# Rotary attention: how its first tiles are gathered, cleared and normalised

### What does this kernel compute?

```python
def _layernorm(x, axis=-1, eps=1e-05):
    m = jnp.mean(x, axis=axis, keepdims=True)
    v = jnp.var(x, axis=axis, keepdims=True)
    return (x - m) / jnp.sqrt(v + eps)

def _L1_attn_ref(x, qkv_w, qkv_b, proj_w, proj_b):     # 12 heads of 16
    ...
    qkv = (x @ qkv_w.T + qkv_b).reshape(B, S, 3, NUM_HEADS, HEAD_DIM)
    q, k, v = (qkv[:, :, 0], qkv[:, :, 1], qkv[:, :, 2])
    q = _rope(q).transpose(0, 2, 1, 3)
    k = _rope(k).transpose(0, 2, 1, 3)
    v = v.transpose(0, 2, 1, 3)
    scores = jnp.einsum('bhqd,bhkd->bhqk', q, k) / math.sqrt(HEAD_DIM)
    weights = jax.nn.softmax(scores, axis=-1)
    context = jnp.einsum('bhqk,bhkd->bhqd', weights, v)
    context = context.transpose(0, 2, 1, 3).reshape(B, S, H)
    return context @ proj_w.T + proj_b

h = h + _L0_ffn_ref(_layernorm(h, axis=-1), ...)       # its rows are gathered by token
h = h + _L1_attn_ref(_layernorm(h, axis=-1), ...)
h = h + _L1_ffn_ref(_layernorm(h, axis=-1), ...)
```

### What was edited?

The ring of gathered rows has eight buffers in place of four. Six gathers are issued first, and the rest two tiles ahead of their adding. The zeros and ones in `QK` and `V` are written by VectorE, not by GpSimd. GpSimd's stages get lags smaller by two, which leaves them as they were to each other, and a new order: `divide`, `normalise`, `rotate`, `take`, `add_rows`, where it was `add_rows`, `take`, `divide`, `normalise`, `rotate`. ScalarE takes one square root of a constant at its start. SyncE issues the fetch of the row of ones and of the later weights when 12 tiles have been added. The stages of TensorE and VectorE keep their order.

```diff
+RING_ROWS = 8
...
-        OT = sb("o_t", [P, 2, 3, P])
+        OT, early = sb("o_t", [P, 2, 3, P]), sb("early", [P, 1])
...
-        taken = [k.landing(f"rows_taken{n}") for n in range(4)]
+        taken = [k.landing(f"rows_taken{n}") for n in range(RING_ROWS)]
+        warm_ready = k.count("a_warm_ready")
...
             def _(sp):
+                sp.wait_ge(rows_added.sem, rows_added.after(T - 4))
                 then.ones(sp)
                 for tag in ("f1", "a2", "f2"):
                     k.fetch(sp, tag)
...
                 def take(t):
-                    if t >= 4:
-
-                        pool.wait_ge(rows_added.sem, rows_added.after(t - 3))
-                    pool.indirect_dma_start(out=k.taken[:, t % 4, :], out_offset=None, in_=k.dram["routed_y"],
-                                            in_offset=bass.IndirectOffsetOnAxis(ap=k.token_row[:, t:t + 1], axis=0)).then_inc(taken[t % 4].sem, 16)
+                    n = t % RING_ROWS
+                    if t >= RING_ROWS:
+
+                        pool.wait_ge(rows_added.sem, rows_added.after(t - RING_ROWS + 1))
+                    pool.indirect_dma_start(out=k.taken[:, n, :], out_offset=None, in_=k.dram["routed_y"],
+                                            in_offset=bass.IndirectOffsetOnAxis(ap=k.token_row[:, t:t + 1], axis=0)).then_inc(taken[n].sem, 16)
...
-                for t in range(4):
+                for t in range(6):
                     take(t)
-                pool.memset(QK[:, :, :], 0.0)
-                pool.memset(V[:, :, 1:HEADS, 16:HP], 0.0)
-                pool.memset(V[:, :, 0, 17:HP], 0.0)
-
-                pool.memset(V[:, :, 0, 16:17], 1.0).then_inc(zeros_ready.sem, 1)
-
-                pool.wait_ge(zeros_ready.sem, zeros_ready.after(1))
...
                 def rotate(t):
                     pool.wait_ge(turned_in.sem, turned_in.after(t + 1))
+                    if t == 0:
+                        pool.wait_ge(zeros_ready.sem, zeros_ready.after(1))
...
-                in_stages(k, (2, add_rows), (0, lambda t: take(t) if t >= 4 else None), (11, divide), (6, normalise), (8, rotate),
-                          (18, lambda t: then.normalise(pool, t)))
+                in_stages(k, (9, divide), (4, normalise), (6, rotate), (4, lambda t: take(t + 6) if t + 6 < T else None), (0, add_rows),
+                          (16, lambda t: then.normalise(pool, t)))
...
+                act.activation(early[:, :], k.ones[:, 0:1], ACT.Sqrt).then_inc(warm_ready.sem, 1)
                 act.wait_ge(zeros_ready.sem, zeros_ready.after(1))
...
             def _(dve):
+                dve.memset(QK[:, :, :], 0.0)
+                dve.memset(V[:, :, 1:HEADS, 16:HP], 0.0)
+                dve.memset(V[:, :, 0, 17:HP], 0.0)
+                dve.memset(V[:, :, 0, 16:17], 1.0).then_inc(zeros_ready.sem, 1)
                 dve.memset(XT[C:P, :, :, :], 1.0)
```

More of the change, by code:

```diff
@@ L1158, in take @@
                 def take(t):
-                    if t >= 4:
-                        pool.wait_ge(rows_added.sem, rows_added.after(t - 3))
-                    pool.indirect_dma_start(out=k.taken[:, t % 4, :], out_offset=None, in_=k.dram["routed_y"],
-                                            in_offset=bass.IndirectOffsetOnAxis(ap=k.token_row[:, t:t + 1], axis=0)).then_inc(taken[t % 4].sem, 16)
+                    n = t % RING_ROWS
[3 more added lines that the diff above has]
+                                            in_offset=bass.IndirectOffsetOnAxis(ap=k.token_row[:, t:t + 1], axis=0)).then_inc(taken[n].sem, 16)
                 def add_rows(t):
-                    pool.wait_ge(taken[t % 4].sem, taken[t % 4].after(16 * (t // 4 + 1)))
+                    n = t % RING_ROWS
+                    pool.wait_ge(taken[n].sem, taken[n].after(16 * (t // RING_ROWS + 1)))
                     h = k.H[:, t, :]
-                    pool.tensor_tensor(h, h, k.taken[:, t % 4, :], ALU.add).then_inc(rows_added.sem, 1)
-                for t in range(4):
+                    pool.tensor_tensor(h, h, k.taken[:, n, :], ALU.add).then_inc(rows_added.sem, 1)
+                for t in range(6):
                     take(t)
-                pool.memset(QK[:, :, :], 0.0)
-                pool.memset(V[:, :, 1:HEADS, 16:HP], 0.0)
-                pool.memset(V[:, :, 0, 17:HP], 0.0)
-                pool.memset(V[:, :, 0, 16:17], 1.0).then_inc(zeros_ready.sem, 1)
-                pool.wait_ge(zeros_ready.sem, zeros_ready.after(1))
                 def normalise(t):
@@ L1359, in rotary_attention @@
         for s in taken:
-            s.passed(16 * T // 4)
+            s.passed(16 * T // RING_ROWS)
         zeros_ready.passed(1)
+        warm_ready.passed(1)
         fixed_ready.passed(1)
@@ L3052, in build @@
         k.weights(ctx, "a1", ("w", "wo", "rope"))
-        k.token_row, k.taken = ctx.enter_context(nc.sbuf_tensor("token_row", [P, T], I32)), k.keep("taken_rows", [P, 4, D])
+        k.token_row, k.taken = ctx.enter_context(nc.sbuf_tensor("token_row", [P, T], I32)), k.keep("taken_rows", [P, RING_ROWS, D])
         with ExitStack() as routed:
```

### What did one profiled run look like?

One profiled execution on the slowest core, in us unless ns is written; L12 is line 12 of the kernel. 1 busy time (PEld: TensorE's weight loads), 2 busy tenths in 40 slices (PEclk: granted clock), 3 DMA queues, 4 the chain that ended last, 5 costly groups with the idle time before them and its releaser, 6 DMA issues. The chain is left out here.

```text
span 1277.4 us, 23751 instructions; the slowest of 8 cores (1260.1 to 1277.4 us)
## 1 busy us (share of the span) xinstructions
PE 912.0 (71%) x9292; PEld 757.1 (59%) x9292; DVE 798.0 (62%) x2158; ACT 412.9 (32%) x935; POOL 273.9 (21%) x288
## 2 busy tenths in 40 slices
PE   2256775473299936777787789996858897984638
PEld 1034543372299934656666579995746677974527
DVE  0663789866033426999579758985746883116763
ACT  0134765411122212344322154542316533222012
POOL 0011444421400037553200104441220220000000
PEclk9667876575599978989899699997969896985558
DMA  7206000005300056000000000000000006000000
GB/s 191 53 30 201 1 2 1 1 30 175 118 20 23 21 152 211 13 2 3 1 1 2 1 1 2 2 2 1 1 0 2 1 1 246 1 2 3 5 1 7
DMA packets 23444, 48.69 MB, mean 38 GB/s; under 512 B 7569, under 2 KB 18886, under 8 KB 22438
## 3 DMA queue, kind: packets, MB, share of 16 engines
q1 hardware_dynamic: 21798, 44.04, 11.4%
q0 software_dynamic: 1536, 3.15, 0.8%
HBM read 40.10 MB, written 7.08 MB: 37 GB/s over the span
## 5 line engine op out<-in xcount | busy, mean ns | idle before, releaser
L2009 DVE STREAM_TRANSPOSE a_probs_blocks<-a_scores 32x384 f32<-32x384 f32 x128 | 72.9, 569 | 9.0 <-POOL a_scores L1890 7.5
L632 PE MATMUL psum<-f_xt_slot,f_slot_w 128*128 128x128 f32 x552 | 67.3, 280 | 0.0
L632 PEld LDWEIGHTS psum<-f_xt_slot,f_slot_w 128*128 128x128 f32 x552 | 65.3, 196 | 0.5 <-ACT f_xt_slot L663 0.5
L698 DVE TENSOR_TENSOR f_y<-psum,f0b_w 128x192 f32<-128x192 f32 x23 | 8.2, 358 | 67.6 <-PE psum L644 67.6
L1906 PE MATMUL psum<-a_w,a_xt 128*128 128x384 f32 (+1 forms) x128 | 43.0, 484 | 9.6 <-DVE a_probs_blocks L2043 8.0
L644 PE MATMUL psum<-f_slot_w,f_hidden 128*128 128x192 f32 x276 | 48.5, 326 | 0.0
L1917 PE MATMUL psum<-identity,a_qn 128*128 128x128 f32 x96 | 20.1, 366 | 37.3 <-POOL a_qn L1880 37.2
L878 DVE BATCH_NORM_STATS2 bn_stats<-residual 128x6 f32<-128x192 f32 x100 | 35.9, 360 | 15.4 <-POOL residual L1168 12.4
L644 PEld LDWEIGHTS psum<-f_slot_w,f_hidden 128*128 128x128 f32 x276 | 44.4, 190 | 0.0
L364 PE MATMUL psum<-f_xt,f_w 128*128 128x256 f32 x168 | 43.3, 409 | 0.5 <-PEq L1068 0.5
L1162 POOL DMA_INDIRECT taken_rows<-routed_y,token_row x16 | 16.0, 999 | 126.5 <-POOLq L592 123.8
(11 more groups left out here) (513 smaller groups left out, 2587.8 us busy)
## 6 DMA issues: line engine op xcount, KB each, us to landing
f0a_w<-in_f0a_w SPq DMA_DIRECT2D x1, 6144.0 KB, 23.8
f0b_w<-in_f0b_w SPq DMA_DIRECT2D x1, 5376.0 KB, 19.8
f_w<-in_f_w SPq DMA_DIRECT2D x1, 4096.0 KB, 17.8
tok_x<-in_tok_x SPq DMA_DIRECT2D x4, 896.0 KB, 13.8
f2late_w<-in_f2late_w SPq DMA_DIRECT2D x1, 3072.0 KB, 13.9
routed_x<-zeros SPq DMA_DIRECT2D x1, 2208.0 KB, 8.5
routed_y<-f_y SPq DMA_DIRECT2D x23, 96.0 KB, 1.6
a_w<-in_a_w SPq DMA_DIRECT2D x3, 576.0 KB, 6.0
```

Source lines behind the costliest of these rows:

```text
L632: last = pe.matmul(ps[:, 2 + 2 * (s % 2) + f // HALF, f % HALF * P:(f % HALF + 1) * P], w1s[:, s % RING, c, f * P:(f + 1) * P], XT[:, s % ...
L2009: last = dve.transpose(PT[out_rows, t % 2, :, rows], SC[rows, t % 3, :, 32 * c:32 * c + 32])
```

### How long did it take before?

| what | before |
|---|---|
| median of the runs | 1281.96 us |
| the profiled execution | 1279.49 us, span 1277.4 us |
| busy: PE, DVE, ACT, POOL | 912.0, 798.0, 412.9, 273.9 us |
| waits for the gathered rows, of `add_rows` (L1168) | 13.3 us, 7 times |
| gather, from issue to landing, min/median/max | 2.7/6.5/11.8 us |
| stretch from 460 to 470 us: granted clock, DMA busy share | 0.51, 0.86 |
| first gather (L1162) | starts at 460.48 us |

### What was predicted before the run?

The prediction took VectorE to set the pace after the start: 18.6 us of added waits for GpSimd's later adds, less 7 us gained at the start, about 11 us slower, gave 1292 us, range 1280 to 1301.

### What happened to the run time?

The edit cost 0.54% of the run time.

The changed kernel takes 1290.69 us (median of five runs, 1286.01 to 1291.36), the kernel before 1282.91 us beside it. The ratio is 1.0054, with a 95% interval of 1.0033 to 1.0075: slower by some 7 us, and clearly so. The profiled execution of the changed kernel took 1286.01 us.

A forecast was written before the change was run, and what follows sets the result against it.

The forecast's parts named there:

- VectorE sets the pace, so its waits count in full: Rounds after the start: VectorE, busy 19.27 of 20 us, sets the pace and waits for GpSimd's later adds.
- What the wait is made of: Within a round: rotation starts 1.16 us after multiplying, takes 1.00, gather 1.03, add 0.59; with gaps about 4.1, before 1.98.
- How many rounds lose how much: VectorE's added waits: 2.1 us in each of three rounds, some 3 in three or four earlier, 0.9 in two without gather.
- The early term: Three or four rounds before output adds: some 3 us each, counted as 3.5 x 3, partly hidden behind waits for TensorE.
- The start: First normalisation at about 472.3 us in place of 479.62, after six early gathers and a root without table load: some 7 us gained.
- The moved clears: Start of the stage: the clears moved to VectorE fit into its wait.
- The late fetch: The late weight fetch starts near 520 us, and nothing needs it for several rounds.
- The sum: Whole kernel: 18.6 us of waits, less the 7 gained at the start, leaves about 11 us slower, 1292 us.
- The way to the other side: Rounds with adds: other waits already cover GpSimd's adds and the start's 7 us stay, for 1275 us; no separate chance given.

### Why was the prediction right?

The main cause of the measured outcome is that GpSimd's adding of a tile's rows stands behind its rotation and the issue of a gather, while VectorE, which sets the pace of the stage, needs that add in the same round. VectorE's waits for the adds grow from 12.4 us in the kernel before to 30.2 us in the changed one. With the old order put back in the changed kernel, and nothing else, they fall to 4.1 us, the stage falls from 180.1 to 161.1 us, and the kernel takes 1269.26 us beside 1280.54 of the kernel before. With the new order alone in the kernel before, it takes 1293.28 us beside 1280.54.

**VectorE sets the pace, so its waits count in full.** This held. In the kernel before it was busy 19.27 of 20 us; two rounds of 6.55 us lasted 9.55 after the change, that is longer by the whole wait (2.9 to 3.0 us), and with GpSimd's old order put back, and the wait gone, they lasted 6.55 again.

**What the wait is made of.** The prediction added it up as the rotation (1.00 us), a gather's issue (1.03) and the add (0.59) behind the start of the multiplying plus 1.16, with gaps about 4.1 us; the trace has 4.07, and VectorE idle for 2.12 us of it. The parts were shown by moving the add in the changed kernel: ahead of the gather's issue the same two rounds last 8.30 us in place of 9.55, and ahead of the rotation too, 7.15 and 6.55. Behind the normalising it costs nothing: with the add between normalising and rotation the kernel takes 1267.12 us beside 1280.54. The Trainium skill, TensorE: Matmul & The Clock Gate, Step-by-step: what each phase is for, says that TensorE is the only engine that reorders; the changed kernel's trace of GpSimd agrees. The rows of the add at 528.86 us had been asked for at 508.45 (no gather of that trace took over 8.2 us to land), and yet it started only when the next gather's issue of 1.04 us, begun at 527.79, was over.

**How many rounds lose how much.** Predicted were 10.5 us in three or four early rounds, 6.3 in three with output adds, and 1.8 in two without a gather, 18.6 in all. Read off the eight cores the early rounds lost 8.9 (2.9 up to the fourth rotation, 6.0 in the next two rounds), the three lost 6.2, the last two 1.5: 16.6 in all. The early term was too large, as the prediction itself hinted (it named waits for TensorE): the kernel before had waits of its own there, mostly for gathers that landed late (in the profile GpSimd waited 3.7, 2.3 and 0.8 us for the rows of three tiles in a row). The first three of these rounds took 16.8 us before and 19.7 after the change, but 13.0 with the old order put back in the changed kernel. The order costs 6.7 us in them, of which the kernel before was already paying 3.8 in other waits.

**The start.** Predicted were 7 us, with the first normalisation some 12.3 us into the stage. Measured were 6.8 us as the median of the cores, for the first normalisation (18.4 to 11.6) and for the first rotation (26.9 to 20.1). Its reasons held. The first normalisation no longer stands behind the fifth tile's late rows. Either half of the change removes that wait: the new order alone brings the first rotation of the kernel before 3.6 us forward, and with the old order put back in the changed kernel it still comes at 20.07 us in place of 20.06, as six gathers issued first let the fifth tile's rows land in time. And the root needs no table load: from the variance of the first four tiles to its inverse root the trace has 2.02 us before (472.60 to 474.62) and 0.52 after (467.58 to 468.10). The Trainium skill, ScalarE: Activation LUTs, What ACT_TABLE_LOAD costs, has about 1.28 us for a load and about 2.66 with a drain; the load's own row shows 1.28 here, and 1.50 were gained, 0.23 of it by a shorter instruction on VectorE (0.40 to 0.17). What is left of the 6.8 us lies in the first four adds, which now come in a row in 2.21 us (464.40 to 466.61), where they took 4.32 (467.57 to 471.89), with a gather's issue and waits for rows between them. This share was only read from the traces and not tried alone. That the late weight fetch leaves the gathers undisturbed, which the prediction didn't count on and a later expectation did, counts for almost nothing: with the fetch put back to the stage's start the first rotation comes at 20.20 us in place of 20.06. The moved clears fitted into VectorE's wait, as predicted: its last clear ended at 462.54 us, its first statistics waited until 465.13.

**The late fetch.** It was put near 520 us, and its first transfer was issued at 519.70. That nothing would miss the weights was right for the changed kernel: with the fetch at once the kernel takes 1287.44 us beside 1280.54, a ratio of 1.0051 against 1.0054.

**The sum.** Predicted were 11 us slower (its terms give 11.6) and 1292 us. The stage became 10.0 us longer (180.1 against 170.1), the kernel by its ratio about 7 us (4.2 to 9.6 by the interval). So the stage was forecast well, and the kernel's loss 4 us too high; that 1292 us lies within 1.3 us of the 1290.69 measured is in part luck. Why less of the stage reached the kernel's time is not shown. In the two profiles the span grew by 10.3 us as the average of the eight cores, but by 6.6 on the slowest, which after the change had entered the stage 3.1 us earlier than the slowest of the kernel before. The prediction had nothing on when each core enters.

The way to the other side that the prediction named, that other waits already cover those for the adds, is refuted by the rounds of 9.55 us. In the first three rounds with a rotation it held in part: they lost 2.9 us together, about 1 us each in place of 3, as other waits of the kernel before went away there.

### What carries over to other kernels?

When stages on an engine that isn't the bottleneck are put in a new order, ask of each which engine waits for its output in the same round, and which wait it now stands behind. A stage that waits for nobody (here the add, once its rows have landed) belongs ahead of one that waits for the engine that sets the pace. A gain at the start of a pipeline is had once, a wait in each round is paid every round: here 6.8 us against 16.6. With the add moved ahead of the rotation, the same change was 0.9% faster than the kernel before, in place of 0.5% slower.

### What did the runs show of the hardware that was not expected?

With the weight fetch put back to the stage's start the DMA engines were at 0.92 and 1.08 in its first two stretches of 10 us, and the gathers still landed in time: median 4.4 us against 2.7, and GpSimd's issues, 1.2 us apart, hid the difference.

With GpSimd's old order put back in the changed kernel, five of the eight cores had a round of 8.8 to 10.5 us in place of 7.7, and the stage lasted 160.1 to 163.3 us on them, 159.3 to 159.6 on the others. On one such core TensorE stopped between two matmuls of one product, and VectorE waited 1.88 us for it (that kernel's timeline of TensorE, then the busy times of two stretches on that core, columns as above):

```profile
527.93 0.81 PE L1218 MATMUL psum<-a_w,a_xt 128*128 128x384 f32 x2
532.01 2.29 PE L1218 MATMUL psum<-a_w,a_xt 128*128 128x384 f32 x4 [3.27 <-issue]
```

```profile
519.00:527.00 8.00, 5.93 (x109) 4.26 (x102) 7.65 (x19) 1.35 (x4) 3.83 (x5) 0.86 1.04 312
527.00:535.00 8.00, 4.73 (x98) 3.47 (x84) 5.84 (x16) 2.11 (x5) 2.82 (x4) 0.79 0.90 377
```

"issue" is time for which the profile shows no releaser. The DMA engines were at 0.90 to 1.04 with the late weight fetch. In the kernel with the add between normalising and rotation, which fetches late too, one core had such a stop of 5.25 us and a round of 10.5. In the three kernels that fetch the weights at the stage's start, no core has a stop of this kind of over 0.3 us ahead of or within these products from 470 to 580 us. That ties the stops to the late fetch without proving it: the fetch falls on other work in those kernels, the old order was not run with the moved clears and the fetch at once, and whether TensorE's own instructions came late stays open. In the changed kernel the waits for the adds leave room in which such a stop doesn't show: one core had a stop of 2.79 us, and its next rotation began without a wait for TensorE.
